# Both running maxima of a block ahead of both running sums on VectorE, in a graph network kernel

## The chip, the cores and the metric

The kernel runs on one core of one Trainium2 chip. The metric is the device time of one execution in microseconds. It stands as the median of 3 runs.

## The reference

The inputs are 100,000 nodes with 64 channels and 25,000 edges whose destinations are sorted. The nodes are layer-normalised and cut at zero. A message `h` is computed for each edge from its two end nodes and its attributes. For each destination the kernel needs the mean, the mean of squares, the maximum and the minimum of `h` over its edges. They feed one matrix product, and a GRU cell updates the node. Cut to what matters:

```
h = concatenate([x_i, x_j, ea], axis=-1) @ W_pre + b_pre
mean = segment_sum(h, dst, n_nodes) / deg
mean_sq = segment_sum(h * h, dst, n_nodes) / deg
mn = where(has, segment_min(h, dst, n_nodes), 0.0)
mx = where(has, segment_max(h, dst, n_nodes), 0.0)
std = sqrt(relu(mean_sq - mean * mean) + 1e-05)
out = concatenate([m, o_id, o_amp, o_att], axis=-1) @ W_post + b_post   # o_* are scaled copies of [mean, mn, mx, std]
r, z = sigmoid(i_r + h_r), sigmoid(i_z + h_z)
n = tanh(i_n + r * h_n)
return (1.0 - z) * n + z * x
```

Nodes without edges get the same GRU with a constant in place of the aggregates.

## The kernel before, in words

The work is cut into 25 blocks, all written out one behind the other. A block has 4096 rows of nodes (`X`, four chunks of 1024 rows, numbered 0 to 3) and 1024 edges (8 tiles, two halves of 512). The last block has two chunks and one half.

**Nodes.** For each chunk `c` of block `i` TensorE turns the scaled rows (`rows_in`), ScalarE cuts them at zero (`take_h`, writes `HT`), TensorE makes four gate products (`gates`, writes `GATE`), ScalarE takes the sigmoids (`gate_r` writes `SR`, `gate_z`) and the tanh (`gate_n` writes `NN`). VectorE does the rest: `reset_n` (L647, `T`), `input_n` (L656, `U`), `keep_old` (L665, `ZH`), `take_new` (L672, `ZN`). TensorE turns the sum back (`rows_out`), and VectorE adds `X` (`add_x`, L683, `OUT`).

**Edges.** TensorE writes the messages of a half into the PSUM tile `EP` (`messages`; the channels stand on partitions 0 to 63, and the same with the opposite sign on 64 to 127, so that one maximum gives both the maximum and the minimum). ScalarE copies them to `H` in SBUF, plain and squared, two instructions of 64x512 each; the second adds one to the semaphore `qk_evac`. VectorE then scans along the edges with `tensor_tensor_scan`: a running sum over `H` into `S` (L699, semaphore `sums_scanned`) and a running maximum over `EP` itself into `MX` (L702, semaphore `scan_done`). Each scan of the second half starts from the last column of the first half's result, as a scalar operand. `means` (L711, writes `MST`) multiplies both halves of `S` with the reciprocal counts; ScalarE squares them (`M2`), `variances` (L716) and `variances_up` (L721) follow, and ScalarE takes the root.

**The block behind.** `post` of block `i - 1` (L1401, L1402) writes its products into the same `EP`; so it waits on `scan_done` of block `i`. Then `post_scaled` (L726) and `post_sum` (L730, `HO`) on VectorE, `turn_ho` on TensorE (L1376), `take_ho` on ScalarE (`HOT`), the edge gates, and the rest of the edge GRU (L735 to L756). GpSimd gathers the rows of the edges and scatters the results; SP issues the larger transfers.

**Order.** Each engine has its queue, an order written out by hand in the function `step` of that engine. Nothing overtakes in a queue. On VectorE a step begins `reset_n(0)`, `input_n(0)`, `add_x` of the block behind, `keep_old(0)`, `take_new(0)`, and then come the scans, `keep_h` (L637), `reset_n(1)`, the edge statistics (L585) and so on. On ScalarE the order there is `gate_n(0)`, `messages(0)`, `take_h(1)`, `messages(1)`, `scale_rows(2)`, `gate_z(1)`, `gate_r(1)`. On TensorE it is `gates(1)`, `rows_in(2)`, `post` of the block behind, `gates(2)`, `turn_ho`. Every ScalarE instruction is recorded at L1061, so ScalarE's work is told apart by tile.

Of the kernel before, what the change touches and what calls it, by code (L numbers as in the profile page):

```python
# [40 lines left out]
EB = P * TILES  # L41
HALF = EB // 2
# [62 lines left out]
def wait(e, sem, value):  # L105

    if isinstance(value, int) and value <= 0:
        return
    e.wait_ge(sem, value)


def gnn_kernel(nc, x, gidx, keys, key_b, attr_r, by_row, by_channel, biases, b_pre, deg_hist, ident, out):
    f32, bf16, i32 = mybir.dt.float32, mybir.dt.bfloat16, mybir.dt.int32
    ALU, ACT, AX = mybir.AluOpType, mybir.ActivationFunctionType, mybir.AxisListType.X

    ctx = ExitStack()
    with ctx:
# [62 lines left out]
        H = sb("H", [P, EB])  # L180
        SEG = sb("SEG", [P, 3, EB])
        KEEP_B, CAP_B, INV_B = (SEG[:, k, :] for k in range(3))
        S = sb("S", [P, EB])
# [16 lines left out]
        TOUT = pb("TOUT", [P, 512])  # L200
        GATE = pb("GATE", [P, 4, 512])
        EP = pb("EP", [P, EB])
# [78 lines left out]
        q = {n: sem(n) for n in names}  # L281
# [13 lines left out]
        def halves_of(b):  # L295
            return tiles_of(b) // TH
# [14 lines left out]
        def _(sp):  # L311
# [31 lines left out]
            def load_segments(b):  # L343
                start = b.times(EB)
                start = start if isinstance(start, int) else sp.snap(start)
                wait(sp, q["means_ready"], b.times(1))
                sp.dma_start(SEG[:, :, :], seg_flat[:, bass.ds(start, EB)].partition_broadcast(P))\
                    .then_inc(q["seg_loaded"], 16)
# [206 lines left out]
        def _(dve):  # L555
# [127 lines left out]
                tt(OUT[:, groups, :].rearrange("p g c -> p (g c)"), X[i.par][:, groups, :].rearrange("p g c -> p (g c)"),  # L683
                   TOUT[:, :], ALU.add).then_inc(q["out_done"], 1)

            def scan(i, h, of=EP):
                if h >= halves_of(i):
                    return

                cols = slice(HALF * h, HALF * h + HALF)  # L690
                dve.wait_ge(q["qk_evac"], i.times(2, h + 1))
                dve.wait_ge(q["seg_loaded"], i.times(16, 16))
                wait(dve, q["sums_scanned"], i.times(2, h))
                wait(dve, q["o_done"], i.next(-1).times(1))
                first = h == 0 and i.j is None and i.off == 0
                before = EB - 1 if h == 0 else HALF - 1
                s0 = 0.0 if first else S[:, before:before + 1]
                m0 = -BIG if first else MX[i.par if h else 1 - i.par][:, before:before + 1]
                dve.tensor_tensor_scan(S[:, cols], KEEP_B[:, cols], H[:, cols], s0, ALU.mult, ALU.add)\  # L699
                    .then_inc(q["sums_scanned"], 1)  # L700
                wait(dve, q["scan_done"], i.times(2, h))
                dve.tensor_tensor_scan(MX[i.par][:, cols], CAP_B[:, cols], of[:, cols], m0, ALU.min, ALU.max)\  # L702
                    .then_inc(q["scan_done"], 1)

            def means(i):

                dve.wait_ge(q["scan_done"], i.times(2, halves_of(i)))
                if chunks_of(i) == CHUNKS:
                    wait(dve, q["o_done"], i.times(1))
                e = slice(0, P * tiles_of(i))  # L710
                tt(sums_of(i)[:, e], S[:, e], INV_B[:, e], ALU.mult).then_inc(q["means_ready"], 1)  # L711
# [46 lines left out]
            def step(i, new=True, old=True):  # L758


                p, n = i.next(-1), i.next()
                reset_n(i, 0)
                input_n(i, 0)
                if old:
                    add_x(p, 3)
                keep_old(i, 0)
                take_new(i, 0)
                scan(i, 0)
                scan(i, 1)
                keep_h(i)  # L770
                reset_n(i, 1)
                if new:
                    edge_stats(n)
                input_n(i, 1)
                if new:
                    row_stats(n, 0)
                keep_old(i, 1)
                take_new(i, 1)
                if old:
                    post_scaled(p)  # L780
                if new:
                    row_stats(n, 1)
                if old:
                    post_sum(p)
                means(i)
                if new:
                    row_stats(n, 2)
                reset_n(i, 2)
                variances(i)
                input_n(i, 2)  # L790
                variances_up(i)
                if old:
                    edge_reset_n(p, 0)
                keep_old(i, 2)
                if old:
                    edge_input_n(p, 0)
                if new:
                    row_stats(n, 3)
                add_x(i, 0)
                if new:  # L800
                    centre_edges(n)
                    rstd(n)
                    shifts(n)
                take_new(i, 2)
                if new:
                    weights(n)
                if old:
                    edge_reset_n(p, 1)
                    edge_input_n(p, 1)
                add_x(i, 1)  # L810
                if new:
                    weighted(n)
                reset_n(i, 3)
                input_n(i, 3)
                keep_old(i, 3)
                if old:
                    edge_mix_less(p)
                    edge_mix_times(p)
                take_new(i, 3)
                if old:  # L820
                    edge_mix_plus(p)
                add_x(i, 2)
# [125 lines left out]
            b0, b1 = At(None, 0), At(None, 1)  # L948
# [47 lines left out]
            keep_old(b0, 3)  # L996
            edge_stats(b1)
            take_new(b0, 3)
            scan(b0, 0)
            rstd(b1)  # L1000
            shifts(b1)
            scan(b0, 1)
            means(b0)
            centre_edges(b1)
            add_x(b0, 2)
# [15 lines left out]
            def last_step(i, p):  # L1021

                reset_n(i, 0)
                input_n(i, 0)
                add_x(p, 3)
                keep_old(i, 0)
                take_new(i, 0)
                post_scaled(p)
                post_sum(p)
                scan(i, 0, TOUT)  # L1030
                means(i)
                keep_h(i)
                reset_n(i, 1)
                input_n(i, 1)
                variances(i)
                variances_up(i)
                edge_reset_n(p, 0)
                edge_input_n(p, 0)
                keep_old(i, 1)
                take_new(i, 1)  # L1040
                add_x(i, 0)
                edge_reset_n(p, 1)
                edge_input_n(p, 1)
                post_scaled(i, LAST_TILES, LAST_POST)
                post_sum(i, LAST_TILES, LAST_POST)
                add_x(i, 1)
                edge_mix_less(p)
                edge_mix_times(p)
                edge_mix_plus(p)
                edge_reset_n(i, 0, LAST_GATES)  # L1050
                edge_input_n(i, 0, LAST_GATES)
                edge_mix_less(i, LAST_TILES)
                edge_mix_times(i, LAST_TILES)
                edge_mix_plus(i, LAST_TILES)
# [4 lines left out]
        def _(act):  # L1059
# [98 lines left out]
            def messages(i, h, of=EP):  # L1158
                if h >= halves_of(i):
                    return  # L1160

                act.wait_ge(q["qk_done"], i.times(2, h + 1))
                wait(act, q["scan_done"], i.next(-1).times(2, h + 1))
                cols = slice(HALF * h, HALF * h + HALF)
                act_on(H[0:C, cols], of[0:C, cols], ACT.Copy)
                act_on(H[C:P, cols], of[C:P, cols], ACT.Square).then_inc(q["qk_evac"], 1)
# [137 lines left out]
        def _(pe):  # L1304
# [29 lines left out]

            def counts_by_tile():
                pe.wait_ge(q["cnt_loaded"], 16)
                pe.wait_ge(q["scan_done"], 2)
                half = RC // 2
                tr(EP[:, 0:half], CNT_T[:, 0, :], ID[0:half, 0:half])
                tr(EP[:, P:P + half], CNT_T[:, 1, :], ID[0:half, 0:half]).then_inc(q["products"], 1)  # L1340
# [53 lines left out]

            def post(b, scans, tiles=TILES, to=EPT):
                pe.wait_ge(q["std_ready"], b.times(1, 1))
                if scans is not None:
                    pe.wait_ge(q["scan_done"], scans.times(2, halves_of(scans)))
                for t in range(tiles):
                    cols = slice(P * t, P * t + P)  # L1400
                    mm(to[:, t, :], sums_of(b)[:, cols], OW1[:, 0:P], start=True, stop=False)  # L1401
                    last = mm(to[:, t, :], MX[b.par][:, cols], OW2[:, 0:P], start=False, stop=True)  # L1402
                last.then_inc(q["o_done"], 1)
# [83 lines left out]
            def last_step(i, p):  # L1487
# [6 lines left out]
                turn_ho(p)  # L1494
                gates(i, 1)
                edge_gates(p, 0)
                pe.wait_ge(q["scan_done"], i.times(2, 1))
                rows_out(i, 0)
                edge_gates(p, 1)
# [68 lines left out]
```

## Time and profile before

| what | value |
|---|---|
| median of 3 runs | 935.91 us (935.36 to 937.05) |
| the profiled execution's own time | 935.87 us |
| its span, first to last instruction | 934.0 us |
| VectorE busy | 840.4 us, 90% of the span |
| TensorE busy (matmul) | 805.1 us, 86% |
| ScalarE busy | 779.0 us, 83% |
| GpSimd busy | 659.9 us, 71% |
| mean granted TensorE clock | 0.977 of full speed |

The profiled execution takes 1.9 us more than its span. The table gives averages; the order in which the engines wait for each other inside one block is read from the timelines below. A block is one turn of the loop that is written out.

### The profile page before, as it was taken

How to read it: one execution, taken by the hardware profiler on the slowest of the kernel's cores; microseconds unless marked ns; L12 is line 12 of the kernel's file. 1: busy time of each engine (PE TensorE's matmuls, PEld its weight loads, DVE VectorE, ACT ScalarE, POOL GpSimd, SP SyncE). 2: the span in 40 equal slices, each digit the busy share in tenths (PEclk: the TensorE clock that was granted, in tenths of full speed). 3: DMA queues.
4: the chain of work that ended last, by engine and by line, in shares of the span. 5: the costliest groups of instructions: out<-in, count | busy, mean ns of one | idle time of the engine just before them, and what ended most of it. 6: DMA issues, size and time to landing. Idle time of an engine off the chain costs nothing. (4 is left out here: it accounts for less than half of the span.)

```text
span 934.0 us, 13455 instructions
## 1 busy us (share of the span) xinstructions
PE 805.1 (86%) x3753; PEld 503.3 (54%) x3801; DVE 840.4 (90%) x1694; ACT 779.0 (83%) x1618; POOL 659.9 (71%) x641
## 2 busy tenths in 40 slices
PE   3838889999999999999999999999999999999970
PEld 2424565565565565565565565565565565565650
DVE  6887999999999999999999999999999999999860
ACT  3886888988988988988988988988988988989850
POOL 7787477777777777777777777777777777762144
PEclk9969999999999999999999999999999999999995
DMA  4723254254254254254354354254254354352210
GB/s 156 193 83 120 77 188 127 90 186 127 93 188 129 92 189 128 94 190 128 97 188 129 96 188 128 100 185 129 99 186 128 100 186 128 100 183 89 101 74 25
DMA packets 46220, 121.77 MB, mean 130 GB/s; under 512 B 14790, under 2 KB 17932, under 8 KB 40130
## 3 DMA queue, kind: packets, MB, share of 16 engines
q1 hardware_dynamic: 26894, 102.01, 31.8%
q0 software_dynamic: 18816, 18.07, 8.1%
q10 hardware_dynamic: 436, 0.83, 0.2%
q8 instruction: 31, 0.51, 0.2%
q14 instruction: 43, 0.35, 0.1%
HBM read 82.24 MB, written 39.86 MB: 131 GB/s over the span
## 5 line engine op out<-in xcount | busy, mean ns | idle before, releaser
L440 POOL DMA_INDIRECT XG<-in_x,GIDX x392 | 405.7, 1035 | 120.2 <-issue 112.7
L1361 PE MATMUL GATE<-HT,DW 128*128 128x512 f32 x784 | 368.5, 608 | 17.9 <-ACT HT L1061 16.1
L1061 ACT ACTIVATE XN<-X,SHIFT,RSTD 128x64 f32<-128x64 f32 x784 | 270.2, 434 | 4.7 <-DVE SHIFT L618 4.1
L455 POOL DMA_INDIRECT out<-RES,FIRST_SIDX x196 | 211.3, 1078 | 73.0 <-issue 58.3
L1361 PEld LDWEIGHTS GATE<-HT,DW 128*128 128x128 f32 x784 | 138.7, 192 | 174.6 <-issue 97.3
L1061 ACT ACTIVATE NN<-U,DB 128x512 f32<-128x512 f32 x98 | 71.1, 726 | 66.8 <-DVE U L656 66.6
L1424 PE MATMUL EP<-SW,HOT 128*128 128x256 f32 x384 | 98.5, 379 | 1.2
L606 DVE BATCH_NORM_STATS2 STATS<-X 128x6 f32<-128x128 f32 x392 | 85.9, 285 | 6.4 <-DMA X<-in_x 6.4
L1370 PE MATMUL TOUT<-ID,ZH 128*128 128x128 f32 x392 | 60.6, 277 | 29.3 <-DVE OUT L683 29.3
L647 DVE SCALAR_TENSOR_TENSOR T<-GATE,DB,SR 128x512 f32<-128x512 f32 x98 | 73.1, 746 | 12.7 <-ACT SR L1061 11.4
L1370 PEld LDWEIGHTS TOUT<-ID,ZH 128*128 128x128 f32 x392 | 45.3, 141 | 71.5 <-issue 66.7
L1424 PEld LDWEIGHTS EP<-SW,HOT 128*128 128x128 f32 x384 | 73.2, 191 | 13.4 <-issue 0.3
L450 POOL TENSOR_TENSOR RES<-DG,XG 128x512 f32<-128x512 f32 (+1 forms) x25 | 31.1, 1246 | 69.6 <-DVE DG L756 69.6
L1061 ACT ACT_TABLE_LOAD x57 | 73.1, 1283 | 4.0 <-issue 3.1
L656 DVE TENSOR_TENSOR U<-T,GATE 128x512 f32<-128x512 f32 x98 | 67.2, 685 | 9.0 <-DVE T L647 1.0
L1401 PE MATMUL EP<-ROWP,MST 128*128 128x128 f32 x384 | 74.8, 276 | 0.0
L1402 PE MATMUL EP<-ROWP,MX 128*128 128x128 f32 x384 | 74.2, 275 | 0.0
L1061 ACT ACTIVATE GATE<-GATE,DB 128x512 f32<-128x512 f32 x98 | 63.6, 649 | 6.0 <-PE GATE L1361 5.4
L672 DVE SCALAR_TENSOR_TENSOR ZN<-GATE,NN 128x512 f32<-128x512 f32 x98 | 67.0, 684 | 1.4 <-ACT NN L1061 1.4
L699 DVE TENSOR_TENSOR_SCAN S<-SEG,S,H 128x512 f32<-128x512 f32 x48 | 61.1, 1272 | 7.5 <-ACT H L1061 7.3
L1061 ACT ACTIVATE SR<-GATE,DB 128x512 f32<-128x512 f32 x98 | 66.8, 681 | 1.2 <-PE GATE L1361 0.9
L665 DVE TENSOR_TENSOR ZH<-HT,GATE 128x512 f32<-128x512 f32 x98 | 66.5, 678 | 0.3 <-ACT GATE L1061 0.3
(193 smaller groups left out, 1350.9 us busy)
## 6 DMA issues: line engine op xcount, KB each, us to landing
SEG<-seg_rows SPq DMA_DIRECT2D x25, 1536.0 KB
out<-OUT SPq DMA_DIRECT2D x24, 1024.0 KB, 5.0
X<-in_x SPq DMA_DIRECT2D x23, 1024.0 KB
parked<-RES SPq DMA_DIRECT2D x25, 256.0 KB
XG<-in_x,GIDX POOLq DMA_INDIRECT x392
out<-RES,FIRST_SIDX POOLq DMA_INDIRECT x196
ATT<-attr_rows SPq DMA_DIRECT2D x75, 30.0 KB
X<-in_x SPq DMA_DIRECT2D x3, 512.0 KB, 8.1
```

What stands on the lines that cost most here:

```text
L440: pool.indirect_dma_start(XG[b.slot][:, t, w, :], None, x, bass.IndirectOffsetOnAxis(GIDX[:, at:at + 1], 0)).then_inc(gathered[b.slot], 16)
L455: pool.indirect_dma_start(out, bass.IndirectOffsetOnAxis(index[:, at + t:at + t + 1], 0), results[:, t, :], None, bounds_check=bound, oob_ ...
L606: last = dve.bn_stats(STATS[:, k, :, :].rearrange("p w k -> p (w k)"), X[b.par][:, 2 * k:2 * k + 2, :].rearrange("p g c -> p c g"))
L647: making("t", stt(T[:, :], GATE[:, 2, :], DB[:, 2:3], SR[c % 2][:, :], ALU.add, ALU.mult))
L656: tt(U[c % 2][:, :], T[:, :], GATE[:, 3, :], ALU.add).then_inc(q["t_u"], 1)
L672: stt(ZN[c % 2][:, :], GATE[:, 1, :], 1.0, NN[c % 2][:, :], ALU.subtract, ALU.mult, reverse0=True)\
L1061: return act.activation(out_, in_, func, **kw)
L1361: mm(GATE[:, g, :], DW[:, g, :], HT[c % 2][:, :], start=True, stop=True).then_inc(q["gates_done"], 1)
L1370: last = mm(TOUT[:, P * k:P * k + P], part[c % 2][:, P * k:P * k + P], ID[:, :], is_transpose=True, start=part is ZH and k == 0, stop=part ...
L1401: mm(to[:, t, :], sums_of(b)[:, cols], OW1[:, 0:P], start=True, stop=False)
L1402: last = mm(to[:, t, :], MX[b.par][:, cols], OW2[:, 0:P], start=False, stop=True)
L1424: last = mm(to[:, t, :], HOT[:, cols], SW[:, :], start=False, stop=t % 2 == 1, skip_group_check=True)
```

## The change

`scan` did, for one half, first the sum and then the maximum. It was called for half 0 and then for half 1, so VectorE ran sum 0, maximum 0, sum 1, maximum 1. It is now two functions. `scan_max` and `scan_sum` run as maximum 0, maximum 1, sum 0, sum 1. The first block keeps `rstd` and `shifts` of the next block in the middle, between the pair of maxima and the pair of sums. The last block, of one half, runs maximum, sum.

`means` waits on the sums now, the rewriting of `H` by ScalarE too, and some waits are added where `scan_done` alone no longer says that `H` was written and read (`qk_evac` on TensorE, `scan_done` on SP). No instruction with data is added or taken away.

```diff
@@ load_segments (SP)
+                wait(sp, q["scan_done"], b.times(2))
                 wait(sp, q["means_ready"], b.times(1))
@@ VectorE
-            def scan(i, h, of=EP):
+            def scan_max(i, h, of=EP):
                 if h >= halves_of(i):
                     return
 
                 cols = slice(HALF * h, HALF * h + HALF)
-                dve.wait_ge(q["qk_evac"], i.times(2, h + 1))
                 dve.wait_ge(q["seg_loaded"], i.times(16, 16))
-                wait(dve, q["sums_scanned"], i.times(2, h))
                 wait(dve, q["o_done"], i.next(-1).times(1))
                 first = h == 0 and i.j is None and i.off == 0
                 before = EB - 1 if h == 0 else HALF - 1
-                s0 = 0.0 if first else S[:, before:before + 1]
                 m0 = -BIG if first else MX[i.par if h else 1 - i.par][:, before:before + 1]
-                dve.tensor_tensor_scan(S[:, cols], KEEP_B[:, cols], H[:, cols], s0, ALU.mult, ALU.add)\
-                    .then_inc(q["sums_scanned"], 1)
+                dve.wait_ge(q["qk_evac"], i.times(2, h + 1))
                 wait(dve, q["scan_done"], i.times(2, h))
                 dve.tensor_tensor_scan(MX[i.par][:, cols], CAP_B[:, cols], of[:, cols], m0, ALU.min, ALU.max)\
                     .then_inc(q["scan_done"], 1)
 
+            def scan_sum(i, h):
+                if h >= halves_of(i):
+                    return
+
+                cols = slice(HALF * h, HALF * h + HALF)
+                first = h == 0 and i.j is None and i.off == 0
+                before = EB - 1 if h == 0 else HALF - 1
+                s0 = 0.0 if first else S[:, before:before + 1]
+                dve.wait_ge(q["seg_loaded"], i.times(16, 16))
+                dve.wait_ge(q["qk_evac"], i.times(2, h + 1))
+                wait(dve, q["sums_scanned"], i.times(2, h))
+                dve.tensor_tensor_scan(S[:, cols], KEEP_B[:, cols], H[:, cols], s0, ALU.mult, ALU.add)\
+                    .then_inc(q["sums_scanned"], 1)
+
             def means(i):
 
-                dve.wait_ge(q["scan_done"], i.times(2, halves_of(i)))
+                dve.wait_ge(q["sums_scanned"], i.times(2, halves_of(i)))
@@ step on VectorE
-                scan(i, 0)
-                scan(i, 1)
+                scan_max(i, 0)
+                scan_max(i, 1)
+                scan_sum(i, 0)
+                scan_sum(i, 1)
@@ the first block
-            scan(b0, 0)
+            scan_max(b0, 0)
+            scan_max(b0, 1)
             rstd(b1)
             shifts(b1)
-            scan(b0, 1)
+            scan_sum(b0, 0)
+            scan_sum(b0, 1)
             means(b0)
@@ the last block
-                scan(i, 0, TOUT)
+                scan_max(i, 0, TOUT)
+                scan_sum(i, 0)
@@ messages on ScalarE
-                wait(act, q["scan_done"], i.next(-1).times(2, h + 1))
+                wait(act, q["sums_scanned"], i.next(-1).times(2, h + 1))
@@ counts_by_tile on TensorE
+                pe.wait_ge(q["qk_evac"], 2)
                 pe.wait_ge(q["scan_done"], 2)
@@ post on TensorE
-                if scans is not None:
+                if scans is None:
+                    pe.wait_ge(q["scan_done"], b.times(2, halves_of(b)))
+                else:
+                    pe.wait_ge(q["qk_evac"], scans.times(2, halves_of(scans)))
                     pe.wait_ge(q["scan_done"], scans.times(2, halves_of(scans)))
@@ last_step on TensorE
+                pe.wait_ge(q["qk_evac"], i.times(2, 1))
                 pe.wait_ge(q["scan_done"], i.times(2, 1))
                 rows_out(i, 0)
```

## Rows read from the trace of the kernel before

**Rows 1.** The head of the page: span, and busy time of each engine

```profile
span 934.0 us, 13455 instructions
...
PE 805.1 (86%) x3753; PEld 503.3 (54%) x3801; DVE 840.4 (90%) x1694; ACT 779.0 (83%) x1618; POOL 659.9 (71%) x641
```

**Rows 2.** The waits: engine, result, line, releaser: us in total, times, longest

```profile
DVE T L647 <- ACT SR L1061: 11.4, 26, 1.6
DVE MST L716 <- ACT M L1061: 10.5, 23, 1.2
...
DVE S L699 <- ACT H L1061: 7.3, 21, 1.2
...
DVE T L726 <- PE EP L1402: 1.5, 1, 1.5
```

**Rows 3.** Timeline of VectorE, block 13: start, us, engine, line, operation, count [idle before]

```profile
495.46 0.69 DVE L745 TENSOR_TENSOR DG<-HO,NG 128x512 f32<-128x512 f32 x1
496.18 0.69 DVE L750 TENSOR_TENSOR DG<-DG,RZ 128x512 f32<-128x512 f32 x1
...
502.22 1.28 DVE L699 TENSOR_TENSOR_SCAN S<-SEG,S,H 128x512 f32<-128x512 f32 x1 [0.27 <-ACT H L1061]
503.42 1.26 DVE L702 TENSOR_TENSOR_SCAN MX<-SEG,MX,EP 128x512 f32<-128x512 f32 x1
504.59 1.26 DVE L699 TENSOR_TENSOR_SCAN S<-SEG,S,H 128x512 f32<-128x512 f32 x1
505.77 1.26 DVE L702 TENSOR_TENSOR_SCAN MX<-SEG,MX,EP 128x512 f32<-128x512 f32 x1
506.94 0.69 DVE L637 SCALAR_TENSOR_TENSOR HO<-EC,RSTD 128x512 f32<-128x512 f32 x1
508.00 0.75 DVE L647 SCALAR_TENSOR_TENSOR T<-GATE,DB,SR 128x512 f32<-128x512 f32 x1 [0.37 <-ACT SR L1061]
...
517.88 1.22 DVE L716 TENSOR_TENSOR MST<-MST,M 64x1024 f32<-64x1024 f32 x1 [0.42 <-ACT M L1061]
...
537.22 1.28 DVE L699 TENSOR_TENSOR_SCAN S<-SEG,S,H 128x512 f32<-128x512 f32 x1 [0.27 <-ACT H L1061]
```

**Rows 4.** Timeline of ScalarE, same block

```profile
500.99 1.19 ACT L1061 ACTIVATE H<-EP 64x512 f32<-64x512 f32 x2
...
502.71 1.18 ACT L1061 ACTIVATE H<-EP 64x512 f32<-64x512 f32 x2
...
507.29 0.68 ACT L1061 ACTIVATE SR<-GATE,DB 128x512 f32<-128x512 f32 x1
...
515.68 1.08 ACT L1061 ACTIVATE HOT<-EP 128x512 f32<-128x512 f32 x2 [0.78 <-PE EP L1376]
516.79 1.06 ACT L1061 ACTIVATE M<-MST 64x1024 f32<-64x1024 f32 x1
...
519.85 0.72 ACT L1061 ACTIVATE NN<-U,DB 128x512 f32<-128x512 f32 x1 [0.35 <-DVE U L656]
```

**Rows 5.** Busy us (x count) of each engine in one stretch, PEclk, DMA

```profile
485.00:503.00 18.00, 16.11 (x71) 9.20 (x72) 17.19 (x32) 17.88 (x37) 13.23 (x13) 1.00 0.28 97
```

**Rows 6.** Timeline of TensorE, same block

```profile
506.73 0.66 PE L1350 MATMUL TIN<-ID,XN 128*128 128x128 f32 x4 [0.17 <-ACT XN L1061]
507.22 0.41 PE L1401 MATMUL EP<-ROWP,MST 128*128 128x128 f32 x2
...
515.01 1.06 PE L1376 MATMUL EP<-ID,HO 128*128 128x128 f32 x8 [0.60 <-DVE HO L730]
```

**Rows 7.** Timeline of VectorE, blocks 0 and 1

```profile
54.64 1.60 DVE L699 TENSOR_TENSOR_SCAN S<-SEG,H 128x512 f32<-128x512 f32 x1
...
90.00 0.88 DVE L606 BATCH_NORM_STATS2 STATS<-X 128x6 f32<-128x128 f32 x4 [1.26 <-DMA X<-in_x]
```

**Rows 8.** Timeline of VectorE, the last block

```profile
891.12 1.26 DVE L702 TENSOR_TENSOR_SCAN MX<-SEG,MX,TOUT 128x512 f32<-128x512 f32 x1
892.41 0.69 DVE L711 TENSOR_TENSOR XN<-S,SEG 128x512 f32<-128x512 f32 x1
```


## The prediction

> **What bounds the kernel now.** I read the head of the page first. VectorE is busy for 840.4 of 934.0 us, ScalarE for 779.0 and TensorE for 805.1 [rows 1]. No engine is full, so averages don't decide; the chain inside one block does. The page's chain of work that ended last reaches back only a few microseconds, so I followed the chain through the waits and the timelines.
>
> The waits of VectorE that come back in nearly every block are three: `T` for ScalarE's `SR` (11.4 us in all), `MST` at L716 for ScalarE's `M` (10.5) and the first scan for ScalarE's `H` (7.3) [rows 2]. In block 13 the reader finds them as 0.37, 0.42 and 0.27 us, and the first scan of the next block starts at 537.22, 35.0 us after 502.22 [rows 3]. Every block from 1 to 23 has this shape (blocks 1, 2, 7 and 23 differ by parts of a microsecond in one wait).
>
> Now the chain. ScalarE starts `NN` at 519.85, released by VectorE's `U` [rows 4]; in the block before, the same stretch of ScalarE is busy for 17.88 of 18.00 us [rows 5]. It carries ScalarE to the first `H` (ends 500.99 + 1.19 = 502.18), the second `H` (502.71 + 1.18 = 503.89) and `SR` (507.29 + 0.68 = 507.97) [rows 4]. `T` starts at 508.00, 0.03 behind that [rows 3]. From there VectorE runs to `HO` of the block behind, TensorE turns it at 515.01 after 0.60 idle, released by that `HO` [rows 6], ScalarE copies it at 515.68 after 0.78 idle, then makes `M`, which ends at 516.79 + 1.06 = 517.85 [rows 4], and VectorE's L716 starts at 517.88 [rows 3]. `U` comes next and releases the `NN` at 519.85. So the loop is: ScalarE from `NN` to `SR`, VectorE from `T` to `HO`, TensorE, ScalarE, VectorE to `U`. The scans lie beside ScalarE's part of it. They have slack, and how much is what matters. `keep_h` starts at 506.94 and lasts 0.69, so it ends at 507.63 [rows 3]. A VectorE instruction that waits for nothing starts some 0.09 before the end of the one ahead (505.77 against 504.59 + 1.26 = 505.85; 506.94 against 505.77 + 1.26 = 507.03) [rows 3]. So `T` could have started at 507.54. The slack is 508.00 - 507.54 = 0.46 us.
>
> **The change, part by part.** Four scans stay four scans, with the same shapes, so busy time is unchanged: 1.26 us each, 1.28 for one that starts on a wait [rows 3]. What changes is what each can start on.
>
> *Maximum 0* starts where sum 0 did, since both want the first `H`: 502.22. Cost nothing.
>
> *Maximum 1* needs the second `H`, which ends at 503.89 [rows 4]. Before, the scan that wanted it came third, at 504.59 [rows 3], and `H` was ready 0.70 earlier. Now it comes second, and by maximum 0 alone it could start at 502.22 + 1.28 + 0.03 = 503.53. It has to wait until 503.89 + 0.04 = 503.93 (the 0.04 is that from 502.18 to 502.22). The second instruction started at 503.42 before, so this step is 0.51 later. Behind it in VectorE's queue stand both sums, `keep_h` and `T`; for these wait ScalarE's next `NN` and, further on, TensorE's turn of `HO`.
>
> *Sum 0* follows maximum 1 without needing it: 1.20 later, as 503.42 stood to 502.22 for a scan started on a wait [rows 3]. That is 505.13.
>
> *Sum 1* needs the last column of sum 0, which is directly in front of it. Before, a maximum lay between. The trace has no scan directly behind the one it needs, but two near cases: `DG` behind `DG`, 496.18 against 495.46 + 0.69 = 496.15 [rows 3], and `MST` behind the last maximum, 892.41 against 891.12 + 1.26 = 892.38 [rows 8]. Both start 0.03 after the end. So 505.13 + 1.26 + 0.03 = 506.42, which is 1.29 instead of 1.17: 0.12 more. The second dependent pair, maximum 1 on maximum 0, costs nothing of its own, as the wait for `H` covers it.
>
> *keep_h* starts 1.17 to 1.20 later; I take 1.19: 507.61. `T` follows 0.69 - 0.09 = 0.60 later: 508.21, instead of 508.00. So 0.67 of delay at `keep_h`, less 0.46 of slack, puts 0.21 us into the loop.
>
> Does it stay there? The wait of 0.42 before L716 is next, and it can't absorb it, for `M` is released through `HO`, which comes 0.21 later itself (the 0.60 and 0.78 idle in front of TensorE's turn and ScalarE's copy [rows 4, 6] show that both wait for it). So the period goes from 35.0 to 35.21.
>
> *Number of blocks.* Blocks 1 to 23 have both halves. In block 1 VectorE then waits 1.26 us for a load of `X` [rows 7], which hides its 0.21. That leaves 22 x 0.21 = 4.6 us. In block 0 VectorE's order is the chain from the first scan at 54.64 on [rows 7]: two dependent pairs, 2 x 0.12 = 0.24, as my estimate; both `H` are early there, since VectorE wasn't waiting for the first. The last block swaps two scans of one length, and `means` stands directly behind the scan it waits for in both orders (the 0.03 above): nothing.
>
> *The other edits* cost nothing. TensorE's `post` gets a wait for `qk_evac`, given at 503.89, and it starts only at 507.22. Its wait for `scan_done` ends earlier, at about 503.93 + 1.28 = 505.21 instead of 507.03. But `rows_in(2)` stands in front of it in the queue and starts at 506.73, waiting for ScalarE's `XN` [rows 6]. `post` comes 0.49 later, so there is nothing to gain. ScalarE's next `H` now waits for the sums of the block before, finished some 28 us earlier. SP's segment load waits for the maxima and then, as before, for the later `means`.
>
> Sum against the profiled execution's own 935.87, which is 0.04 under the median: 935.87 + 4.6 + 0.24 = 940.7 us. A measurement of this kernel can tell about 0.2%, 1.9 us, from no change; so the bounds are 934.0 and 937.8.
>
> **A rule to weigh.** The overlap of 0.09 and the start 0.03 after the end say that a directly needed result costs 0.12 us here [rows 3]. The Trainium skill (VectorE: DVE Perf Modes, section "The DRAIN you can't avoid") says that the next instruction waits for the pipe to empty anyway and that a semaphore between two costs nothing extra. By that rule sum 1 would start no later than any scan. The trace speaks against it.
>
> **The rivals.**
>
> *A dependent scan costs nothing* (the rule above). As a mechanism of this kernel: sum 1 starts 1.17 behind sum 0. Then 0.21 - 0.12 = 0.09 a block, 22 x 0.09 = 2.0, nothing in block 0: 937.9 us. Only the wait for the second `H` is left. Against it stand the `DG` pair and the `MST` behind a scan.
>
> *The delay is absorbed.* If L716 waited for something on ScalarE that does not come from `HO`, its 0.42 would take the 0.21, and only block 0's part stays: 936.1 us. The two idle gaps of 0.60 and 0.78 speak against it.
>
> *It is faster because EP comes free earlier.* Maximum 1 ends 1.82 us earlier (505.21 against 507.03). If `post` were held by `scan_done`, and VectorE by `post`, `HO` and `M` would come earlier and the 0.42 at L716 would go: 22 x 0.42 = 9.2 gained, against 4.9 lost, 931.5 us. It decides if `post` starts before 507.22 in its block. Against it: `rows_in(2)` is in front, and VectorE waited for `post` once in the whole run, for 1.5 us [rows 2].
>
> *The slack of 0.46 is not there.* If ScalarE's `SR` moved with the scans, the whole 0.67 would stay: 22 x 0.67 = 14.7, 950.9 us. ScalarE needs nothing from the scans of its own block before `SR`, by its queue, which speaks against it.
>
> **How the numbers follow.** Chances: forecast 0.70, dependent scan free 0.12, absorbed 0.06, slack missing 0.06, faster 0.06. The forecast's own range: upwards, the second dependent pair, maximum 1 on maximum 0, might cost its 0.12 on top of the wait for `H` instead of under it, 22 x 0.12 = 2.6 more, 943.3; downwards the dependent scan free, 937.9. I give 937.4 to 943.4, which leaves out about 0.18. Slower: 0.70 + 0.06 + half of 0.12 = 0.82; the other half and the absorbed case make 0.12 within 0.2%; faster 0.06.
>
> **What would show it.** In a middle block: maximum 0 with the wait of 0.27 that sum 0 had; a wait of about 0.43 for `H` before maximum 1; sum 1 at 1.29 behind sum 0, not 1.17; the wait for `SR` before `T` gone; the waits for `M` unchanged at about 0.42; periods of 35.21; TensorE's `post` still right behind `rows_in(2)`, its start unchanged against `H`. The forecast is wrong if the second `H` ends earlier or later against the first, if ScalarE's stretch between `NN` and `H` changes its length, or if the wait for `SR` survives, which would mean that the slack was larger.

## The result, and the profile after

The changed kernel takes 945.77 us (median of 4 runs, 945.07 to 946.84), against 936.48 us for the kernel before on the same chip (median of 4, 935.36 to 938.26). The ratio is 1.0098, with a 95% interval of 1.0079 to 1.0118. So the change costs 9.3 us, about twice what was forecast. The prediction, 940.7 us in a range of 937.4 to 943.4, had the sign right and the size wrong. The profiled execution takes 945.77 us, its span 944.1.

The head of the page shows that the busy times of VectorE and ScalarE hardly moved, which answers to [rows 1] (840.4 and 779.0 before). TensorE's 810.7 stands against 805.1; no matmul was added, but the trace of before has 48 fewer of them on record (3753 against 3801).

```profile
span 944.1 us, 13577 instructions
...
PE 810.7 (86%) x3801; PEld 500.9 (53%) x3801; DVE 841.7 (89%) x1694; ACT 779.0 (83%) x1618; POOL 668.9 (71%) x641
```

The waits of VectorE, to be held against [rows 2]:

```profile
DVE MX L699 <- ACT H L1077: 21.7, 46, 1.2
DVE MST L727 <- ACT M L1077: 10.6, 23, 1.2
...
DVE T L648 <- ACT SR L1077: 4.2, 4, 1.6
...
DVE T L737 <- PE EP L1422: 1.5, 1, 1.5
```

The wait for `H` now comes twice a block (46 times instead of 21, 21.7 us instead of 7.3). The wait for `SR` has nearly gone (26 times before, 4 now). The wait for `M` is as it was. Here is the timeline of VectorE in block 13, to be held against [rows 3]:

```profile
507.58 1.28 DVE L699 TENSOR_TENSOR_SCAN MX<-SEG,MX,EP 128x512 f32<-128x512 f32 x1 [0.46 <-ACT H L1077]
509.28 1.28 DVE L699 TENSOR_TENSOR_SCAN MX<-SEG,MX,EP 128x512 f32<-128x512 f32 x1 [0.42 <-ACT H L1077]
510.48 2.67 DVE L713 TENSOR_TENSOR_SCAN S<-SEG,S,H 128x512 f32<-128x512 f32 x2
513.07 0.67 DVE L638 SCALAR_TENSOR_TENSOR HO<-EC,RSTD 128x512 f32<-128x512 f32 x1
513.65 0.75 DVE L648 SCALAR_TENSOR_TENSOR T<-GATE,DB,SR 128x512 f32<-128x512 f32 x1
...
523.53 1.22 DVE L727 TENSOR_TENSOR MST<-MST,M 64x1024 f32<-64x1024 f32 x1 [0.43 <-ACT M L1077]
...
543.03 1.28 DVE L699 TENSOR_TENSOR_SCAN MX<-SEG,MX,EP 128x512 f32<-128x512 f32 x1 [0.45 <-ACT H L1077]
```

And ScalarE, against [rows 4], with TensorE, against [rows 6], behind it:

```profile
506.18 1.21 ACT L1077 ACTIVATE H<-EP 64x512 f32<-64x512 f32 x2
...
507.90 1.18 ACT L1077 ACTIVATE H<-EP 64x512 f32<-64x512 f32 x2
...
512.48 0.68 ACT L1077 ACTIVATE SR<-GATE,DB 128x512 f32<-128x512 f32 x1
...
525.50 0.72 ACT L1077 ACTIVATE NN<-U,DB 128x512 f32<-128x512 f32 x1 [0.36 <-DVE U L657]
```

```profile
511.92 0.66 PE L1367 MATMUL TIN<-ID,XN 128*128 128x128 f32 x4 [0.16 <-ACT XN L1077]
512.41 0.39 PE L1421 MATMUL EP<-ROWP,MST 128*128 128x128 f32 x2
...
520.66 1.07 PE L1393 MATMUL EP<-ID,HO 128*128 128x128 f32 x8 [0.94 <-DVE HO L741]
```

The period is 543.03 - 507.58 = 35.45 us instead of 35.0. The reader can cut it into pieces. From the end of the second `H` to `T` it was 508.00 - 503.89 = 4.11 us; now it is 513.65 - (507.90 + 1.18) = 4.57. From `T` to the `NN` at the end of the loop it was 519.85 - 508.00 = 11.85; now 525.50 - 513.65 = 11.85. ScalarE's stretch from `NN` to the second `H` is the rest and is unchanged. So all of the 0.46 lies between the second `H` and `T`, and `T` follows the scans there: `SR` ends at 513.16 and is no longer waited for. TensorE's `post` starts 0.49 behind `rows_in(2)`, as before.

0.46 us in each of 22 turns of the loop is 10.1 us, the difference between the spans of 944.1 and 934.0. A few single turns of both profiles are 0.1 to 0.4 us off their usual length, and this nearly cancels. The first scan of block 2 starts at 117.08 (117.07 before), so in these two profiles nothing is lost ahead of it. Block 0 in the changed kernel, with `means` of the kernel before behind it, and the wait for `X` in block 1 of the changed kernel:

```profile
54.55 1.21 DVE L699 TENSOR_TENSOR_SCAN MX<-SEG,EP 128x512 f32<-128x512 f32 x1
55.90 1.28 DVE L699 TENSOR_TENSOR_SCAN MX<-SEG,MX,EP 128x512 f32<-128x512 f32 x1
...
60.34 1.23 DVE L722 TENSOR_TENSOR MST<-S,SEG 128x1024 f32<-128x1024 f32 x1
```

```profile
60.34 1.23 DVE L711 TENSOR_TENSOR MST<-S,SEG 128x1024 f32<-128x1024 f32 x1
```

```profile
89.84 0.88 DVE L607 BATCH_NORM_STATS2 STATS<-X 128x6 f32<-128x128 f32 x4 [1.85 <-DMA X<-in_x]
```

`means` starts at 60.34 in both, and the first scan 0.09 earlier now (54.55 instead of 54.64). The dependent starts are there (maximum 1 comes 1.35 behind maximum 0), but the first sum of the kernel before took 1.60 us [rows 7] where the first maximum now takes 1.21. In block 1 the wait for the load of `X` takes up what is lost there.

Inside those 4.57 us two steps are longer than forecast:

- Maximum 1 starts at 509.28, 0.20 behind the end of its `H` at 509.08. The forecast had 0.04. Maximum 0 shows the same: 507.58 against 507.39.
- The pair of sums (one row, x2) takes 2.67 us. With 1.28 for the second, sum 1 starts 1.39 behind sum 0; the forecast had 1.29.

Together 0.26 us a block, which with the 0.21 forecast makes 0.47, within rounding the 0.46 measured. Where these 0.16 and 0.10 come from was open, and is what the experiments went for.

### The profile page after: what moved, and what is told of

Same layout as the page of the kernel before. It is cut to its first block and busy times, and to the rows that moved or that the text cites. A ratio compares the mean times of both kernels' runs of the same rounds, so it can differ in the third digit from the quotient of the medians.

```text
span 944.1 us, 13577 instructions
## 1 busy us (share of the span) xinstructions
PE 810.7 (86%) x3801; PEld 500.9 (53%) x3801; DVE 841.7 (89%) x1694; ACT 779.0 (83%) x1618; POOL 668.9 (71%) x641
## 5 line engine op out<-in xcount | busy, mean ns | idle before, releaser
L441 POOL DMA_INDIRECT XG<-in_x,GIDX x392 | 398.4, 1016 | 120.3 <-issue 107.1
L456 POOL DMA_INDIRECT out<-RES,FIRST_SIDX x196 | 228.4, 1165 | 72.6 <-issue 58.6
L1378 PEld LDWEIGHTS GATE<-HT,DW 128*128 128x128 f32 x784 | 136.8, 192 | 179.6 <-issue 81.3
L699 DVE TENSOR_TENSOR_SCAN MX<-SEG,MX,EP 128x512 f32<-128x512 f32 x47 | 60.1, 1279 | 20.9 <-ACT H L1077 20.6
```

The lines of the kernel that those rows point to most:

```text
L441: pool.indirect_dma_start(XG[b.slot][:, t, w, :], None, x, bass.IndirectOffsetOnAxis(GIDX[:, at:at + 1], 0)).then_inc(gathered[b.slot], 16)
L456: pool.indirect_dma_start(out, bass.IndirectOffsetOnAxis(index[:, at + t:at + t + 1], 0), results[:, t, :], None, bounds_check=bound, oob_ ...
L1378: mm(GATE[:, g, :], DW[:, g, :], HT[c % 2][:, :], start=True, stop=True).then_inc(q["gates_done"], 1)
```

## The experiments

**What the compiled programs say.** Each `wait_ge` in front of an instruction becomes a wait in the instruction stream of the engine. VectorE's stream around the scans of one middle block, from both compiled programs, reads (opcode, line, what it waits for, what it signals):

```
before
EventSemaphore        waits sums_scanned
EventSemaphore        waits o_done, seg_loaded
TensorScalarPtr L699  waits qk_evac       signals sums_scanned
TensorScalarPtr L702  waits scan_done     signals scan_done
...
changed
EventSemaphore        waits qk_evac
EventSemaphore        waits scan_done, o_done
TensorScalarPtr L699  waits seg_loaded    signals scan_done
...
EventSemaphore        waits sums_scanned, qk_evac
TensorScalarPtr L713  waits seg_loaded    signals sums_scanned
```

A scan carries one wait itself, the one that is written first. The others stand ahead of it as instructions of their own. Before, `qk_evac` was written first and was carried. In the changed kernel `seg_loaded` is written first, which has long been given, and the semaphore that really comes last stands in an instruction ahead. The Trainium skill (Perfetto Trace Analysis, section "Identifying Dependency Chains") says that an instruction that waits on several engines may have `EventSemaphore` instructions ahead of it with the further conditions; the listings agree. What it costs is in the runs. This gave theory W below.

The trace holds these waiting instructions too, though its views leave them out. In block 13 of the changed kernel the second `H` ends at 509.08. The waiting instruction on `qk_evac` runs from 509.12 to 509.14, the one behind it, long satisfied, from 509.19 to 509.24, and maximum 1 starts at 509.28.

All ratios are to runs of the kernel before on the same chip. Since the first two blocks vary by one or two us from run to run (block 1 waits for loads; the first scans of blocks 1 and 2 lie 36.2 to 39.2 us apart in the profiles), the period of block 13 is given too.

**The waits in the other order.** Edit to the changed kernel:

```diff
@@ scan_max
+                dve.wait_ge(q["qk_evac"], i.times(2, h + 1))
                 dve.wait_ge(q["seg_loaded"], i.times(16, 16))
...
-                dve.wait_ge(q["qk_evac"], i.times(2, h + 1))
                 wait(dve, q["scan_done"], i.times(2, h))
@@ scan_sum
+                wait(dve, q["sums_scanned"], i.times(2, h))
                 dve.wait_ge(q["seg_loaded"], i.times(16, 16))
                 dve.wait_ge(q["qk_evac"], i.times(2, h + 1))
-                wait(dve, q["sums_scanned"], i.times(2, h))
```

> The changed kernel with the same waits in another order: in scan_max the wait for qk_evac is written first, in scan_sum the wait for sums_scanned; no data instruction moves. Theory W (the semaphore that comes last must be the first one written, since only that one is carried by the scan itself and the others are instructions of their own ahead of it): each maximum starts 0.03 to 0.04 us behind its H instead of 0.20, sum 1 starts 0.03 behind the end of sum 0 instead of 0.13 or more; block period 35.46 - 0.16 - 0.10 = 35.20 us, about 5.7 us less than the changed kernel: 940.1 us, ratio to before 1.004 to 1.005. Rival P (a scan that reads PSUM, or a scan right behind the scan it needs, simply starts that late): nothing changes, 945.8 us, ratio 1.010. Rival N (the number of waits costs, wherever they stand): also 945.8.

Measured: 938.87 us, ratio 1.0032 (1.0019 to 1.0044). VectorE in block 13, then ScalarE:

```profile
503.68 1.28 DVE L699 TENSOR_TENSOR_SCAN MX<-SEG,MX,EP 128x512 f32<-128x512 f32 x1 [0.28 <-ACT H L1077]
505.38 1.28 DVE L699 TENSOR_TENSOR_SCAN MX<-SEG,MX,EP 128x512 f32<-128x512 f32 x1 [0.42 <-ACT H L1077]
506.57 2.58 DVE L713 TENSOR_TENSOR_SCAN S<-SEG,S,H 128x512 f32<-128x512 f32 x2
509.07 0.67 DVE L638 SCALAR_TENSOR_TENSOR HO<-EC,RSTD 128x512 f32<-128x512 f32 x1
509.65 0.74 DVE L648 SCALAR_TENSOR_TENSOR T<-GATE,DB,SR 128x512 f32<-128x512 f32 x1
...
538.87 1.28 DVE L699 TENSOR_TENSOR_SCAN MX<-SEG,MX,EP 128x512 f32<-128x512 f32 x1 [0.28 <-ACT H L1077]
```

```profile
504.16 1.18 ACT L1077 ACTIVATE H<-EP 64x512 f32<-64x512 f32 x2
```

Maximum 1 now starts at 505.38, 0.04 behind its `H` (505.34), and the pair of sums takes 2.58 instead of 2.67. `H` to `T` is 4.31 us, where the prediction's steps gave 4.32 (508.21 - 503.89). The period is 538.87 - 503.68 = 35.19. With the waits in this order the changed order of scans does what the prediction worked out, and rivals P and N fall: the same scans stand in the same order, and by the trace as many waiting instructions stand ahead of each. The time is 1.2 us under the 940.1 expected, though the period is the expected one.

**One half of that edit at a time.**

> The changed kernel with only the waits of scan_max in the other order (qk_evac first); scan_sum as changed. Theory W: both maxima start 0.03 behind their H, sum 1 still starts 0.13 or more behind sum 0; period 35.46 - 0.16 = 35.30 us, first scan to T about 6.07 (the maximum and its H move together), time about 942.3 us, ratio to before 1.006 to 1.007.

Measured: 940.99 us, ratio 1.0044 (1.0031 to 1.0057), period 35.29. Maximum 1 starts 0.03 behind `H` (506.01 + 1.18 = 507.19) and the sums still take 2.67:

```profile
506.01 1.18 ACT L1077 ACTIVATE H<-EP 64x512 f32<-64x512 f32 x2
```

```profile
507.22 1.28 DVE L699 TENSOR_TENSOR_SCAN MX<-SEG,MX,EP 128x512 f32<-128x512 f32 x1 [0.42 <-ACT H L1077]
508.42 2.67 DVE L713 TENSOR_TENSOR_SCAN S<-SEG,S,H 128x512 f32<-128x512 f32 x2
```

> The changed kernel with only the waits of scan_sum in the other order (sums_scanned first); scan_max as changed. Theory W: both maxima start 0.20 behind their H, sum 1 starts 0.03 behind sum 0; period 35.46 - 0.10 = 35.36 us, first scan to T 5.97, time about 943.6 us, ratio 1.008. The gains of e9 and e10 should add to that of e1_wanted_first (0.27 us a block): if each alone gives nothing, the two delays lie beside each other and not behind each other.

Measured: 944.66 us, ratio 1.0079 (1.0062 to 1.0096), period 35.35. Maximum 1 starts at 507.89, 0.20 behind its `H` (506.51 + 1.18 = 507.69), and the sums take 2.58:

```profile
506.51 1.18 ACT L1077 ACTIVATE H<-EP 64x512 f32<-64x512 f32 x2
```

```profile
507.89 1.28 DVE L699 TENSOR_TENSOR_SCAN MX<-SEG,MX,EP 128x512 f32<-128x512 f32 x1 [0.42 <-ACT H L1077]
509.08 2.58 DVE L713 TENSOR_TENSOR_SCAN S<-SEG,S,H 128x512 f32<-128x512 f32 x2
```

The periods fall by 0.16 and 0.10, and by 0.26 together: the two delays add. The ratio of the first came out lower than expected (1.006 to 1.007), though its period is the expected one. The first two blocks vary by as much, but that they account for it is not shown.

**The same done to the kernel before.** `qk_evac` is written behind `seg_loaded` in `scan`, all else as before:

```diff
-                dve.wait_ge(q["qk_evac"], i.times(2, h + 1))
                 dve.wait_ge(q["seg_loaded"], i.times(16, 16))
+                dve.wait_ge(q["qk_evac"], i.times(2, h + 1))
```

> The kernel before with one edit: in scan, the wait for qk_evac is written behind the one for seg_loaded, so it is no longer the first. Theory W: sum 0 of each block starts 0.15 to 0.20 us behind the end of its H instead of 0.04; the scans then end that much later, and this is less than the slack of 0.46 in front of T, so the wait for SR in front of T stays but its idle shrinks from 0.37 to about 0.20; T stays at 0.03 behind SR, period 35.0, time as before (ratio 1.000). Rival P (kind of source operand decides): sum 0 reads SBUF, so it still starts 0.04 behind H, and nothing at all changes. If there were no slack in front of T, the time would be 23 x 0.17 = 3.9 us longer, ratio 1.004.

Measured: 936.11 us, ratio 1.0004 (0.9994 to 1.0014), period 35.0.

```profile
503.10 1.28 DVE L699 TENSOR_TENSOR_SCAN S<-SEG,S,H 128x512 f32<-128x512 f32 x1 [0.34 <-issue]
...
508.82 0.75 DVE L647 SCALAR_TENSOR_TENSOR T<-GATE,DB,SR 128x512 f32<-128x512 f32 x1 [0.31 <-ACT SR L1061]
```

```profile
501.81 1.21 ACT L1061 ACTIVATE H<-EP 64x512 f32<-64x512 f32 x2
```

Sum 0 starts 0.08 behind `H` (503.02) instead of 0.04 (0.09 before rounding, in every middle block). The direction is that of theory W, the size is not the 0.15 to 0.20 expected. Here the wait on `qk_evac` stands in the last instruction ahead of the scan, while in the changed kernel one more follows it. The slack in front of `T` took the delay, as expected: idle 0.31 instead of 0.37, no change in time. The profile names "issue" as what ended the idle time, instead of `H`. In the changed kernel, where the scan does not carry that wait either, it names `H`: so "issue" behind a known producer is a reason to look at which wait is carried, and its absence says nothing.

**The same elsewhere in the kernel.** In the kernel before, `input_n` makes `U` from `T` right in front of it, and the wait on `T` is written last. Edit: it is written first.

> The kernel before with the waits of input_n in another order: the one on T, the result of the instruction in front, is written first. Theory W (only the wait written first is carried by the instruction): U starts 0.03 behind the end of T instead of 0.13 in chunks 0 and 3, where U follows T directly. These two stand where VectorE has time to spare in front of H (0.27 of idle becomes about 0.4), so the time stays: ratio 0.999 to 1.000. Rival (T is slow to be seen, or U slow to start since it reads PSUM): U still starts 0.13 behind T.

Measured: 935.44 us, ratio 0.9996 (0.9986 to 1.0005). The kernel before has

```profile
498.59 0.75 DVE L647 SCALAR_TENSOR_TENSOR T<-GATE,DB,SR 128x512 f32<-128x512 f32 x1
499.47 0.69 DVE L656 TENSOR_TENSOR U<-T,GATE 128x512 f32<-128x512 f32 x1
```

with `U` 0.13 behind the end of `T`, and this kernel

```profile
497.07 0.75 DVE L647 SCALAR_TENSOR_TENSOR T<-GATE,DB,SR 128x512 f32<-128x512 f32 x1
497.85 0.69 DVE L656 TENSOR_TENSOR U<-T,GATE 128x512 f32<-128x512 f32 x1
```

0.03 behind. The idle time in front of the first scan grew from 0.27 to 0.39, as expected, and so the time stayed. So the 0.10 has nothing to do with scans, and it was to be read in the trace of before.

**Is the order of scans itself what costs?** Two orders, both with the waits as in the first experiment. The first is maximum 0, sum 0, maximum 1, sum 1 (in the first block too, with `rstd` and `shifts` in the middle):

```diff
                 scan_max(i, 0)
-                scan_max(i, 1)
                 scan_sum(i, 0)
+                scan_max(i, 1)
                 scan_sum(i, 1)
```

> As e1_wanted_first, but in the order maximum 0, sum 0, maximum 1, sum 1 (the kernel before with the two of each half swapped). No scan stands behind the one it needs, and the second H is wanted third again. Theory (the loss is the wait for the second H in front of maximum 1, plus the start of sum 1 behind sum 0, less 0.46 of slack): no wait for H in front of maximum 1, wait for SR in front of T back at about 0.37, period 35.0, ratio 1.000 (936.5 us). Rival (a maximum ahead of a sum costs by itself, for instance since VectorE and ScalarE then read EP at the same time): slower than before, about 1.004 or more.

Measured: 934.1 us, ratio 0.9983 (0.9971 to 0.9995), period 35.0. There is no wait in front of the second maximum, and the one for `SR` is back:

```profile
503.05 1.25 DVE L699 TENSOR_TENSOR_SCAN MX<-SEG,MX,EP 128x512 f32<-128x512 f32 x1
...
506.40 0.75 DVE L648 SCALAR_TENSOR_TENSOR T<-GATE,DB,SR 128x512 f32<-128x512 f32 x1 [0.34 <-ACT SR L1077]
```

The second keeps both maxima first and puts `keep_h` into the gap:

```diff
                 scan_max(i, 0)
+                keep_h(i)
                 scan_max(i, 1)
                 scan_sum(i, 0)
                 scan_sum(i, 1)
-                keep_h(i)
```

> As e1_wanted_first, with keep_h (0.69 us, needs nothing from the scans) moved between maximum 0 and maximum 1, where VectorE waits for the second H. Theory: keep_h starts 1.20 behind maximum 0, maximum 1 starts 0.60 behind keep_h (1.80 behind maximum 0, where e1 has 1.71), then 1.17, 1.29 and 1.20 to T: 5.46 from maximum 0 to where T could start, and SR lets it start at 5.78. So the slack of before covers all of it: wait for SR back (about 0.23 to 0.32), period 35.0, ratio 1.000 (936.5 us), although both maxima are ahead of both sums. Rival (maxima first costs for another reason, on ScalarE or TensorE): stays at 1.004 or more.

Measured: 934.84 us, ratio 0.9983 (0.9971 to 0.9996), period 35.0.

```profile
501.76 1.28 DVE L699 TENSOR_TENSOR_SCAN MX<-SEG,MX,EP 128x512 f32<-128x512 f32 x1 [0.29 <-ACT H L1077]
502.96 0.67 DVE L638 SCALAR_TENSOR_TENSOR HO<-EC,RSTD 128x512 f32<-128x512 f32 x1
503.54 1.27 DVE L699 TENSOR_TENSOR_SCAN MX<-SEG,MX,EP 128x512 f32<-128x512 f32 x1
504.73 2.59 DVE L713 TENSOR_TENSOR_SCAN S<-SEG,S,H 128x512 f32<-128x512 f32 x2
507.54 0.75 DVE L648 SCALAR_TENSOR_TENSOR T<-GATE,DB,SR 128x512 f32<-128x512 f32 x1 [0.21 <-ACT SR L1077]
```

Both have the period of before. So a maximum in front costs nothing by itself, and with the gap in front of maximum 1 filled, what is left of the delay fits into the slack: sum 1 still starts 1.31 behind sum 0 (2.59 - 1.28), and the wait for `SR` is 0.21 instead of 0.37. The 0.17% by which both come out ahead is not in the periods. In the profiles most of it lies ahead of block 2, where runs differ by that much anyway. Both intervals exclude 1, but no run shows a cause, and I don't claim it as a gain.

**The slack, tested from the other side.** On ScalarE `gate_r(1)` stands ahead of `gate_z(1)`, so `SR` comes earlier:

```diff
                 scale_rows(i, 2)
-                gate_z(i, 1)
                 gate_r(i, 1)
+                gate_z(i, 1)
```

> The kernel before with one edit on ScalarE: in step, gate_r(1) stands ahead of gate_z(1), so SR comes 0.57 us earlier. Theory (T waits for SR with a slack of 0.46 on VectorE's side, and the loop goes through SR): the wait for SR in front of T goes, T starts 5.32 us behind the first scan instead of 5.78, period 35.0 - 0.46 = 34.54 us, time about 936.1 - 23 x 0.46 = 925.5 us, ratio 0.989. Rival (VectorE is not on the loop, or another wait takes the place of this one, such as ScalarE waiting for TensorE's first gate product, or the waits for M and H growing by as much): ratio 0.996 to 1.000.

> The changed kernel with the same edit on ScalarE (gate_r(1) ahead of gate_z(1)). Theory (in the changed kernel T follows the scans without waiting for SR, the slack is used up): an earlier SR buys nothing, T stays 6.07 behind the first scan, period 35.46, ratio to before 1.010. Rival (the loop still goes through SR): faster than the changed kernel by up to 0.46 us a block, ratio 0.999.

> e4_keep_between with gate_r(1) ahead of gate_z(1) on ScalarE. Theory: T could start 5.45 behind maximum 0 there (5.78 less the idle of 0.23 and the overlap of 0.09 to 0.10), so the period becomes 34.67 us, 0.13 more than e5_before_gate_r_first, for the dependent start of sum 1 (0.12); ratio 0.992. So the order of before stays ahead of any with both maxima first. Rival (maxima first helps through the earlier release of EP once VectorE's slack is gone): at or under e5.

> e3_max_sum_max_sum with gate_r(1) ahead of gate_z(1) on ScalarE. Theory: first scan to T 5.32, period 35.0 - 0.46 = 34.54 us, ratio 0.989. e5_before_gate_r_first came to 34.62, since its first sum took 1.34 us instead of 1.28; here a maximum is first. If the sum, now second, is stretched instead (e3 showed 1.30), it stays at 34.6 and the ratio at 0.991 to 0.992.

| kernel | us | ratio (interval) | period, block 13 | first scan to `T` |
|---|---|---|---|---|
| before, `gate_r` first | 928.81 | 0.9918 (0.9905 to 0.9932) | 34.62 | 5.39 |
| changed, `gate_r` first | 944.81 | 1.0097 (1.0082 to 1.0113) | 35.47 | 6.08 |
| `keep_h` between, `gate_r` first | 928.09 | 0.9914 (0.9900 to 0.9927) | 34.68 | 5.47 |
| max, sum, max, sum, `gate_r` first | 926.19 | 0.9875 (0.9858 to 0.9891) | 34.54 | 5.30 |

The changed kernel gains nothing from the earlier `SR`, which shows that `T` there waits for the scans and not for `SR`: `SR` ends at 511.06 + 0.69 = 511.75, and `T` starts only at 512.83, behind `keep_h`.

```profile
511.06 0.69 ACT L1077 ACTIVATE SR<-GATE,DB 128x512 f32<-128x512 f32 x1
```

```profile
512.24 0.67 DVE L638 SCALAR_TENSOR_TENSOR HO<-EC,RSTD 128x512 f32<-128x512 f32 x1
512.83 0.75 DVE L648 SCALAR_TENSOR_TENSOR T<-GATE,DB,SR 128x512 f32<-128x512 f32 x1
```

The orders that keep the slack turn it into time. The last row beats both kernels, by 1.25% against before. With both maxima first and `keep_h` between, the period is 0.14 longer than in the last row, about the 0.12 of the dependent sum. The order of before was expected to stay ahead of it. By the period it does (34.62 against 34.68), by the time the two do not differ beyond their intervals. The first row missed its expected 34.54 by 0.08, since its first sum takes 1.34 us there and `T` follows 0.07 later:

```profile
498.83 1.34 DVE L699 TENSOR_TENSOR_SCAN S<-SEG,S,H 128x512 f32<-128x512 f32 x1 [0.28 <-ACT H L1061]
500.10 1.25 DVE L702 TENSOR_TENSOR_SCAN MX<-SEG,MX,EP 128x512 f32<-128x512 f32 x1
```

With a maximum first, the last kernel has 1.28 and 1.26 in the same places and the expected 34.54. Why a sum is stretched at that moment was not tried.

## Why the prediction was right or wrong

**What bounds the kernel: right.** The loop through ScalarE, `T`, `HO`, `M` and `U` held piece by piece: 11.85 us from `T` to `NN` before and after, and the wait for `M` stayed at 0.43, so nothing absorbed the delay.

**The slack of 0.46: right.** It was used up, and `T` no longer waits for `SR`. The run with an earlier `SR` on the kernel before took 0.38 of it, the one with a maximum first all of it.

**Maximum 0: later than forecast, at no cost.** It was to start where sum 0 did, 0.04 behind its `H`. It starts 0.20 behind. Maximum 1 waits for the second `H` anyway, which covers the 0.16.

**Maximum 1 waits for the second `H`: right in kind, mis-sized.** The wait is there (0.42). But the release after it was put at 0.04, taken from sum 0 in the kernel before, and it measured 0.20. This is the larger part of the miss, 0.16 a block. The release of sum 0 was that of a wait carried by the scan, and the diff moved `qk_evac` behind another wait. This edit stood in the diff, but the prediction's list of edits that cost nothing does not name it: it went into the sum at nothing, without a reason. The run with only that put back takes 0.16 off the period.

**Sum 1 behind sum 0: right in kind, mis-sized.** It was put at 0.03 behind the end, from `DG` on `DG` and `MST` on the maximum [rows 3, 8]. It measured 0.13. Both of those rows are of instructions whose wanted wait is carried. The trace of before also had `U` on `T` at 0.13, the nearer row, for there the wanted wait is not the first written, as in `scan_sum`.

**Block count and ends.** 22 turns is right. The 0.24 us for block 0 did not show: the dependent starts are there, but `means` starts at 60.34 in both kernels. Had it been lost, block 1's wait for `X`, which the prediction lets hide block 1's own delay, would have covered it too. The last block is unchanged.

**The sum.** 22 x 0.21 = 4.6 should have been 22 x 0.46 = 10.1. My upper bound of 943.3 doubled the dependent start and nothing else. It left out what the listing of waits does to a release.

**The rivals.** A free dependent scan is ruled out: even with the wait carried, sum 1 starts 2.58 - 1.28 = 1.30 behind sum 0, against 1.17 for a scan that waits for nothing. Absorbed and faster did not come; `post` never moved. In the rival with the slack missing, `SR` was to move with the scans. It did not: it ends 4.08 us behind the second `H`, before (507.97 - 503.89) and after (513.16 - 509.08).

## What to carry to other kernels

When a diff moves waits about, find out for each instruction which semaphore really comes last, and whether the instruction carries that wait itself. Here that decided between 0.03 and 0.20 us per start, and it cost more (0.26 us a block) than the reordering itself (0.19). Take the price of a dependent or released start only from rows whose waits are written the same way. And a slot in front of a wait is a place for independent work: with the waits put right, `keep_h` in the gap brought the period back to that of before. With the waits as the diff has them this was not run.

## What the runs showed that I had not expected

The start of a VectorE instruction behind what it waits for depends on where that wait stands:

- 0.03 to 0.04 us if the instruction carries it.
- 0.08 to 0.09 if it is the second of two in the last waiting instruction ahead (sum 0 with `qk_evac` moved).
- 0.13 if it is the first of two there (sum 1 in the changed kernel, `U` in the kernel before).
- 0.20 if one more waiting instruction, already satisfied, follows it (both maxima in the changed kernel).

Each of these comes back in nearly every middle block of the profiles that have it. The trace's records of the waiting instructions fit: one with one semaphore lasts 0.02 us, one with two lasts 0.05, and what follows starts 0.04 to 0.05 behind it.

The producer is ScalarE in the second case and VectorE in the third, so it could be what makes the difference. Two things in the traces speak against it. Early in the kernel before, `U` waits for `T` in a waiting instruction that has this one semaphore alone, and starts 0.10 behind it instead of 0.13 (0.11 in the rounded lines), with the same producer:

```profile
33.79 0.75 DVE L647 SCALAR_TENSOR_TENSOR T<-GATE,DB,SR 128x512 f32<-128x512 f32 x1 [0.21 <-ACT SR L1061]
34.65 0.69 DVE L656 TENSOR_TENSOR U<-T,GATE 128x512 f32<-128x512 f32 x1
```

And in the run that swaps the waits of `input_n`, two instructions in a row wait for TensorE's `GATE`: `T` at 72.44, with that wait the first of two, starts 0.15 behind it by the trace, and `U` at 73.35, with it the second of two, 0.09. No run changed the place of the wait alone. Whether the delay grows further with more waiting instructions was not tried.
